# A graph network's last message stage: two of six edge tiles picked on TensorE, with one-hot comparisons up to five chunks wide

## The chip, the cores and the metric

The kernel runs as one program on one core of a Trainium2 chip. Its time is the device time of one execution in microseconds (us), measured from outside; lower is better. A profiled execution, taken separately, shows what each engine did: TensorE (PE, with its weight loads as PEld), VectorE (DVE), ScalarE (ACT), GpSimd (POOL), SyncE (SP) and the DMA queues.

## What is computed

Four graph layers run one after another over 3125 nodes of 64 features and 103125 edges. The edges are sorted by their target node. Each layer normalises the node rows, passes messages along the edges and adds its result to the rows. The change touches the fourth layer:

```python
def _L3_gnn_ref(hid, edge_feat, src, dst, W1, b1, W2, b2):
    edge_in = jnp.concatenate([edge_feat, hid[src]], axis=1)
    msg = jax.nn.relu(edge_in @ W1 + b1)
    msg_sum = jax.ops.segment_sum(msg, dst, num_segments=N_NODES)
    cnt = jax.ops.segment_sum(jnp.ones((msg.shape[0],), dtype=msg.dtype), dst, num_segments=N_NODES)
    reduced = msg_sum / jnp.maximum(cnt, 1.0)[:, None]
    node_in = jnp.concatenate([reduced, hid], axis=1)
    return jax.nn.relu(node_in @ W2 + b2)
```

The product with W1 splits in two: the part on the node rows (`hid @ W1[64:] + b1`) is computed once for each node, and each edge then needs the row of its source node out of that table.

## The kernel before

The kernel is written as stages, each a block that all engines enter and leave together. The order within an engine is written out by hand; engines wait for one another on semaphores. The stages that matter here are `stage_attend_tables` (it prepares tables for the third layer and also holds, on POOL, three additions over all node rows), `stage_attend` (the third layer), `stage_nodes` (it writes the table of node rows, `g_t`, to HBM), `stage_messages` (the fourth layer's edges) and `stage_output`.

`stage_messages` cuts the edges into 403 tiles (T1) of 256 edges (TE), as two halves of 128. A tile needs the table row of each edge's source, 256 rows of 64. There are two ways to get them:

- Fetched tiles: POOL issues two indirect DMAs a tile (L2056), each gathering 128 rows out of `g_t` into one of eight buffers `G`. TensorE multiplies the edge features with the weights (L2088), VectorE adds the gathered rows to the product (L2186), and ScalarE applies the ReLU (L2131) and puts the result into `M`.
- Tiles picked on TensorE (`on_pe`): in groups of GP = 7 tiles, the last two of a group. The whole table lies in SBUF as 25 chunks (NCH) of 128 rows, each value as two 16 bit halves. For the 512 edges of the pair of tiles VectorE makes, for each chunk, a 128x512 one-hot matrix in f16 (L2192): it compares the edges' source numbers, centred and less the partition number (`key`), with the chunk's constant. TensorE multiplies the chunk with its one-hot (L2095) and sums all 25 in one bank, ScalarE copies the sum (L2122), and two short products (L2085) add it to the tile's own product (L2082). Such a chain has 25 one-hots and is worked off some steps ahead of its two tiles; `chunks_of_step` says which chunks belong to which step, and VectorE makes them two steps ahead of TensorE.

The key of a chain is loaded by SP from `src` (L2046): 512 source numbers of 32 bits, repeated to all 128 partitions, one chain ahead into one of two buffers. ScalarE turns them into f16 and subtracts the partition number (L2117). SP's other loads in this stage are the edge features, up to eight tiles ahead (L2041). One-hots go round 32 buffers (HOT).

At each step TensorE also sums the messages of an earlier tile by target node with a small matrix from ScalarE (L2104, one visit a step; L2137 and L2143 prepare the matrix), and VectorE adds the sum to the accumulator (L2198). There are 451 visits, so 48 steps at the end have a visit and no tile. POOL may run up to eight fetched tiles ahead; TensorE's product of tile t waits for VectorE's addition of tile t - 2. `split`, once at the start of the stage, scales the node table and cuts it into two halves (L2171, a flat 1600 columns; L2173, a cast whose target is 25 rows of 64 with gaps; L2174).

In `stage_attend_tables` POOL works through two memsets (L1397, L1399), an iota (L1401), an all-reduce (L1404) and three additions (L1407 to L1411).

Of the kernel before, what the change touches and what calls it, by code (L numbers as in the profile page):

```python
# [8 lines left out]
F16 = mybir.dt.float16  # L9
BF16 = mybir.dt.bfloat16  # L10
I32 = mybir.dt.int32
I16 = mybir.dt.int16
ALU = mybir.AluOpType
# [4 lines left out]
P = 128  # L18
# [1288 lines left out]

CENTER = NODES // 2
AG = 16
AHOT = 8  # L1310
# [43 lines left out]

def stage_attend_tables(nc, m, keep, s_in, x_out, q_out, w_in, w1, w2, w3, bp, bb2, b3, g2, b2, b1, x_t, q_t):

    with ExitStack() as ctx:
# [10 lines left out]
        pair_w, rows, cols = keep["pair_w"], keep["rows"], keep["cols"]  # L1368
        s_wt = sem("at_wt"); s_u = sem("at_u"); s_wo = sem("at_wo"); s_zero = sem("at_zero")
        turned = sem("at_turned"); copied = sem("at_copied"); q_done = sem("at_q_done"); q_ready = sem("at_q")  # L1370
        x_done = sem("at_x"); x_taken0 = sem("at_xs0"); x_taken1 = sem("at_xs1")
# [4 lines left out]
        @block.sync  # L1376
        def _(sp):
            sp.dma_start(x_t.rearrange("a p d -> p a d"), hn).then_inc(x_out, 16)
            for i, row in enumerate((bp, bb2, b3)):
                sp.dma_start(rows[:, i * D:(i + 1) * D], row.partition_broadcast(P)).then_inc(w_in, 16)  # L1380
            sp.wait_ge(s_zero, 1)
            for half in range(2):
                part = slice(half * D, (half + 1) * D)
                for i, w in enumerate((w1, w2, w3)):
                    sp.dma_start(pair_w[part, i * P + half * D:i * P + (half + 1) * D], w).then_inc(w_in, 16)
                for i, col in enumerate((g2, b2, b1)):
                    sp.dma_start(cols[part, i:i + 1], col.unsqueeze(1)).then_inc(w_in, 16)
            for g in range(NG):
                sp.wait_ge(x_taken0, g + 1)
                sp.wait_ge(x_taken1, g + 1)  # L1390
                j = slice(2 * GROUP * g, 2 * GROUP * g + 2 * len(chunks(g)))
                sp.dma_start(q_t[j, :, :].rearrange("j p n -> p j n"), q_all[:, j, :]).then_inc(q_out, 16)
            sp.wait_ge(w_in, WEIGHTS_IN)

        @block.gpsimd
        def _(po):
# [4 lines left out]
            po.iota(downI, pattern=[[0, 1]], base=-CENTER, channel_multiplier=-1).then_inc(s_zero, 1)  # L1401
            po.wait_ge(s_zero, 3)
            po.wait_ge(m.max_in, 6)
            po.partition_all_reduce(gall, gm, P, bass.bass_isa.ReduceOp.max).then_inc(m.max_out, 1)  # L1404
# [42 lines left out]
        @block.scalar  # L1447
        def _(act):
            act.wait_ge(s_zero, 2)

# [512 lines left out]

GP = 7
HOT = 32

# [16 lines left out]
def chunks_of_step(i):  # L1983

    return [(q, a) for q, t in enumerate(chains()) for u in range(GP) if i == t - 5 + u for a in range(u * NCH // GP, (u + 1) * NCH // GP)]


def stage_messages(nc, m, keep, w1, w_out, b_out, o_in, ef_t, src, g_t):

    with ExitStack() as ctx:  # L1990
# [15 lines left out]
        comb = take(D // 2).bitcast(F16)  # L2006
        hot = [take(TE).bitcast(F16) for _ in range(HOT)]
        keyI = [take(2 * TE).bitcast(I32) for _ in range(2)]
        key = [take(TE).bitcast(F16) for _ in range(2)]
        hT = [take(TE).bitcast(F16) for _ in range(2)]  # L2010
        down, downI = take(1), m.colsN[:, 7, 0:1].bitcast(I32)
        gmax, gtop, one_row = take(1), take(1, 1), take(P, 1)
# [11 lines left out]
        acc_ready = sem("ms_acc")  # L2024
        key_ready, hot_ready, hot_used, h_copied = m.key_ready, m.hot_ready, m.hot_used, m.h_copied
        Q0, N0 = len(PICKS), NCH * len(PICKS)
# [4 lines left out]
        def _(sp):  # L2031
# [3 lines left out]
            for t in range(T1):  # L2035
# [6 lines left out]
                if t % GP == 0 and on_pe(t + 2 * GP - 2):  # L2042
                    q = chains().index(t + GP)
                    wait(sp, key_ready, Q0 + q - 1)
                    edges = src[(t + 2 * GP - 2) * TE:(t + 2 * GP) * TE]
                    sp.dma_start(keyI[q % 2], edges.partition_broadcast(P)).then_inc(m.landed_q[q % 2], 16)  # L2046

# [13 lines left out]
        def _(pe):  # L2061
# [7 lines left out]
            for i in range(V2 + 2):  # L2069
# [19 lines left out]
                for q, a in chunks_of_step(i):  # L2089
                    n = q * NCH + a  # L2090
                    if a == 0:
                        pe.wait_ge(s_max, 5)
                        wait(pe, h_copied, Q0 + q - 1)
                    pe.wait_ge(hot_ready, N0 + n + 1)
                    pe.matmul(psH[q % 2], table[:, a, :, :].rearrange("p s d -> p (s d)"), hot[n % HOT],  # L2095
                              start=(a == 0), stop=(a == NCH - 1)).then_inc(hot_used, 1)
# [12 lines left out]
        def _(act):  # L2109
            act.wait_ge(init, 1)  # L2110
            for i in range(-2, V2):
                t = i
                if t % GP == 0 and on_pe(t + 2 * GP - 2):
                    q = chains().index(t + GP)
                    act.wait_ge(m.landed_q[q % 2], -(-(V2 - q % 2) // R) * 16 + 16 * (q // 2 + 1))
                    wait(act, hot_ready, N0 + NCH * (q - 1))
                    nc.scalar.activation(key[q % 2], keyI[q % 2], ACT.Identity, bias=down).then_inc(key_ready, 1)  # L2117
                if on_pe(t + 2) and t % GP == GP - 4:
# [27 lines left out]
        def _(dve):  # L2146
            chain = m.dve_step.on(dve)
            dve.tensor_copy(down, downI)
            dve.memset(w_e, 0.0)
# [26 lines left out]
            for i in range(-1, V2 + 3):  # L2176
                if i == 3:
                    split()
                t = i
                if 0 <= t < T1 and not on_pe(t):  # L2180
# [5 lines left out]
                    dve.tensor_tensor(T[n % 4], psM[t % 2], G[n % R], ALU.add).then_inc(added, 1)  # L2186
                for q, a in chunks_of_step(i + 2):
                    n = q * NCH + a
                    if a == 0:
                        dve.wait_ge(key_ready, Q0 + q + 1)  # L2190
                    wait(dve, hot_used, N0 + n - HOT + 1 if n >= HOT else 0)
                    dve.tensor_scalar(hot[n % HOT], key[q % 2], float(P * a - CENTER), None, ALU.is_equal).then_inc(hot_ready, 1)  # L2192
                v = i - 3
# [92 lines left out]
def build(nc, last0, last, x, src, dst, edges, ea, ea_t, ef, L0_gnn_W, L0_gnn_b, L1_gnn_W1, L1_gnn_b1, L1_gnn_W2, L1_gnn_b2, L1_gnn_W3,  # L2286
# [4 lines left out]
    with ExitStack() as ctx:  # L2291
# [8 lines left out]
        q_t = scratch("q_table", [JPAD, P, P])  # L2300
        g_t = scratch("message_table", [NCH, P, D])
        xv = x.rearrange("(a p) d -> p a d", p=P)
        keep = dict(acc=m.big[:, 0:JPAD * XW].rearrange("p (j c) -> p j c", j=JPAD),
# [13 lines left out]
        stage_attend_tables(nc, m, keep, at_in, x_out, q_out, w_in, L2_gnn_W1, L2_gnn_W2, L3_gnn_W1[D:, :], L2_gnn_bp, L2_gnn_b2, L3_gnn_b1,  # L2317
                            L2_gnn_ln2_g, L2_gnn_ln2_b, L2_gnn_b1, x_t, q_t)
        stage_attend(nc, m, keep, x_out, q_out, ea, ea_t, src, x_t, q_t)
        stage_nodes(nc, m, keep, g_t)  # L2320
        stage_messages(nc, m, keep, L3_gnn_W1[0:D, :], L3_gnn_W2, L3_gnn_b2, o_in, ef, src, g_t)
        stage_output(nc, m, keep, o_in, out)

# [38 lines left out]
```

## Time and profile before

| what | value |
|---|---|
| median of three runs | 3280.72 us (3280.54 to 3282.99) |
| the profiled execution, time | 3279.44 us |
| the profiled execution, span from first to last instruction | 3277.7 us |
| mean granted TensorE clock | 0.936 |
| busy in the span: PE, DVE, ACT, POOL | 2690.8, 2185.7, 1623.1, 1599.0 us |
| POOL's gathers in the message stage (L2056) | 582, busy 607.6 us |
| one-hots of the message stage (L2192) | 1400, busy 348.3 us |

In the views below, a row of a timeline gives start and duration in us, the engine, the line of the kernel, the operation with its target and source, and how many instructions were merged; in square brackets stands how long the engine was idle before, and what ended that. "issue" means that nothing which the profile shows was waited for. A row of a grouped view gives busy time in us and the mean of one instruction in ns, then the idle time ahead of the group and what ended it.

### The profile page before, as it was taken

The numbers are of one execution on the slowest core, as the hardware profiler recorded it, in microseconds if no ns is written. First come the engines' busy times: TensorE is split into PE (matmuls) and PEld (weight loads), VectorE is DVE, ScalarE is ACT, GpSimd is POOL, SyncE is SP. The second block draws the span as 40 slices with busy tenths as digits, with TensorE's granted clock in tenths as the row PEclk, the third lists the DMA queues.
The fourth block names the chain that finished last, engine by engine and source line by source line (L and its number), as shares of the span: only waits on it lengthen the run. The fifth ranks groups of instructions, "written<-read, shape, count | busy, mean of one in ns | idle before, by whom it ended". The sixth has DMA issues, their size and how long they took to land. (4 is left out here: it accounts for less than half of the span.)

```text
span 3277.7 us, 70668 instructions
## 1 busy us (share of the span) xinstructions
PE 2690.8 (82%) x18331; PEld 1814.9 (55%) x18331; DVE 2185.7 (67%) x7716; ACT 1623.1 (50%) x4731; POOL 1599.0 (49%) x1644
## 2 busy tenths in 40 slices
PE   2777777799996799488888889889868888888888
PEld 1566665455553344267777777777844444444446
DVE  6999997566665224567777777777875555565652
ACT  1788886133332000145555555555655555555555
POOL 2122221144442000277777777776047777777770
PEclk7999999899998899789999999999979999999995
DMA  1222222256558766234334334333123333333320
GB/s 37 79 89 89 91 89 72 70 191 202 196 196 320 301 241 240 75 77 85 81 80 85 80 82 85 81 80 73 29 57 79 79 79 79 80 78 79 80 69 13
DMA packets 412218, 349.46 MB, mean 107 GB/s; under 512 B 174824, under 2 KB 342984, under 8 KB 411880
## 3 DMA queue, kind: packets, MB, share of 16 engines
q1 hardware_dynamic: 360296, 286.03, 27.9%
q0 software_dynamic: 42176, 44.91, 7.5%
q10 hardware_dynamic: 9408, 14.34, 1.2%
q8 instruction: 173, 2.83, 0.4%
q14 instruction: 165, 1.35, 0.1%
HBM read 259.07 MB, written 86.00 MB: 105 GB/s over the span
## 5 line engine op out<-in xcount | busy, mean ns | idle before, releaser
L1579 POOL DMA_INDIRECT big<-row_table,src x710 | 674.9, 951 | 217.1 <-issue 172.9
L2056 POOL DMA_INDIRECT big<-message_table,src x582 | 607.6, 1044 | 240.8 <-issue 172.2
L507 PE MATMUL banks<-work 128*128 128x226 f16 x1197 | 311.5, 260 | 104.9 <-DVE work L473 45.1
L2095 PE MATMUL banks<-big 128*128 128x512 f16 x1400 | 373.7, 385 | 7.7 <-DVE big L2174 7.6
L2192 DVE TENSOR_SCALAR big<-big 128x512 f16<-128x512 f16 x1400 | 348.3, 306 | 27.9 <-ACT big L2117 27.7
L899 PE MATMUL banks<-big,work 128*128 128x512 f16 (+1 forms) x1750 | 347.0, 356 | 17.0 <-DVE work L1041 17.0
L964 POOL TENSOR_TENSOR work<-work 128x400 f16<-128x400 f32 x196 | 180.2, 945 | 275.5 <-DVE work L1033 217.8
L1622 PE MATMUL banks<-big 97*128 x902 | 303.9, 420 | 0.7
L1724 DVE TENSOR_REDUCE big<-banks 128x1 f32<-128x256 f32 x451 | 190.3, 422 | 171.1 <-PE banks L1622 157.0
L508 PE MATMUL banks<-work 128*128 128x200 f16 x1197 | 299.8, 250 | 0.0
L509 PE MATMUL banks<-work 128*128 128x200 f16 x1197 | 297.8, 249 | 0.0
L450 POOL COPY work<-work 128x100 f16<-128x100 f16 x120 | 97.8, 821 | 369.0 <-DVE work L473 349.9
L2186 DVE TENSOR_TENSOR big<-banks,big 128x128 f32<-128x128 f32 x291 | 83.9, 288 | 289.5 <-issue 172.3
L1665 ACT ACTIVATE big<-big 128x1 f32<-128x1 f32 x451 | 91.6, 203 | 349.0 <-DVE big L1735 341.4
L2137 ACT ACTIVATE big<-iotaH,rel 128x64 f32<-128x64 f16 x902 | 258.9, 335 | 5.2 <-DVE big L2151 3.6
L899 PEld LDWEIGHTS banks<-big,work 128*128 128x128 f16 x1750 | 156.9, 101 | 186.1 <-DVE work L1041 17.3
L2104 PEld LDWEIGHTS banks<-big 128*64 128x64 f32 x1804 | 152.7, 147 | 193.3 <-issue 192.3
L2131 ACT ACTIVATE big<-big 128x128 f32<-128x128 f32 x291 | 90.0, 309 | 333.6 <-DVE big L2186 323.9
L1115 PE MATMUL banks<-big,work 128*128 128x512 f16 x900 | 203.9, 388 | 56.4 <-DVE work L1199 52.3
L2104 PE MATMUL banks<-big 128*64 x1804 | 217.2, 247 | 22.1 <-issue 11.3
L1605 PE MATMUL banks<-ident,big 128*97 128x128 f32 x710 | 145.8, 288 | 100.6 <-issue 68.8
L928 ACT CAST work<-work 128x400 f16<-128x400 f32 x196 | 101.1, 525 | 236.3 <-DMA work<-weights_dense 235.0
(372 smaller groups left out, 6298.0 us busy)
## 6 DMA issues: line engine op xcount, KB each, us to landing
big<-weights_halves SPq DMA_DIRECT2D x10, 6400.0 KB, 24.2
weights_dense<-work SPq DMA_DIRECT2D x196, 200.0 KB, 1.9
work<-weights_dense SPq DMA_DIRECT2D x196, 200.0 KB, 2.7
weights_halves<-work SPq DMA_DIRECT2D x98, 400.0 KB, 2.7
big<-q_table SPq DMA_DIRECT2D x451, 64.0 KB
big<-in_ef SPq DMA_DIRECT2D x403, 64.0 KB
big<-in_src SPq DMA_DIRECT2D x56, 256.0 KB
big<-in_ea SPq DMA_DIRECT2D x403, 32.0 KB
```

What stands on the lines that cost most here:

```text
L507: pe.matmul(to(CW, CW + CAW), rows[:, 0, t, :], cols[:, t, :], start=False, stop=True, skip_group_check=True)
L508: pe.matmul(to(0, CW), rows[:, 1, t, :], cols[:, t, 0:CW], start=False, stop=True, skip_group_check=True)
L509: pe.matmul(to(0, CW), rows[:, 2, t, :], cols[:, t, 0:CW], start=False, stop=True, skip_group_check=True).then_inc(vis_done, 1)
L899: ins = pe.matmul(m.PB[c % 4][:, 0:width(c)], z[k][:, a, :, :], m.counts(c)[:, a, :], start=(a == 0), stop=(a == NCH - 1))
L1115: pe.matmul(out, z[l % 2][:, a, :, :], weights[:, :, s, a * BP:(a + 1) * BP], start=(a == 0 and s == 0), stop=False)
L1579: po.indirect_dma_start(rows[:, t % RT, s, 0:D], None, x_t.rearrange("a p c -> (a p) c"), bass.IndirectOffsetOnAxis(ap=m.src2[:, s, t:t + ...
L1622: pe.matmul(psS[v % 3], qT[v % R][0:XW, :], XF[0:XW, bass.ds(slot, 1), :].rearrange("p t e -> p (t e)"), start=False, stop=True).then_inc( ...
L2056: po.indirect_dma_start(G[n % R][:, s, :], None, g_t.rearrange("a p c -> (a p) c"), bass.IndirectOffsetOnAxis(ap=m.src2[:, s, t:t + 1], ax ...
L2095: pe.matmul(psH[q % 2], table[:, a, :, :].rearrange("p s d -> p (s d)"), hot[n % HOT], start=(a == 0), stop=(a == NCH - 1)).then_inc(hot_u ...
L2104: ins = pe.matmul(psA[v % 4], oh[v % 4][:, s, :], M[:, bass.ds(slot, 1), s, :].rearrange("p t c -> p (t c)"), start=(s == 0), stop=(s == 1))
L2137: ins = nc.scalar.activation(away[v % 2][:, s, :], m.iotaH[:, 0:BD], ACT.Abs, bias=m.rel2[:, s, v:v + 1], scale=-1.0)
L2192: dve.tensor_scalar(hot[n % HOT], key[q % 2], float(P * a - CENTER), None, ALU.is_equal).then_inc(hot_ready, 1)
```

## The change

Three things change together. The groups become six tiles in place of seven, still with the last two picked on TensorE, so a larger part of the tiles goes that way. One-hots are made up to five chunks at a time: each chain of 25 chunks is cut into batches of 5, 4, 5, 3, 4 and 4 chunks (`BATCHES`), one VectorE instruction each, into one buffer that holds a whole chain. For that the instruction reads n rows of keys, row k already less 128 k, and compares all with one number a partition (`place`), where the chunk's constant stood as an immediate. The rows lie at a pitch of 514 elements (`KEY_ROW`), the target is one run of n x 512.

The keys come from a table in HBM (`keys_t`: five shifted copies of all source numbers in f16) in place of a conversion by ScalarE. `stage_attend_tables` makes that table: ScalarE's queue loads `src`, POOL computes the five shifted copies, SP stores them. In the message stage SP loads five rows of 512 f16 numbers for each chain, repeated to all partitions, and waits for one-hots of an earlier chain where it waited for a conversion; VectorE waits for the load. `split` moves one iteration ahead.

```diff
+SHIFTS = 5
@@ stage_attend_tables
+        s_keys = sem("at_keys")
+        srcI = take(EPAD // P).bitcast(I32)
+        shifted = take(SHIFTS * EPAD // P // 2).bitcast(F16).rearrange("p (k f) -> p k f", k=SHIFTS)
@@ its SP queue, in the loop over the q_table stores
+                if g == NG // 2:
+                    sp.wait_ge(s_keys, 1)
+                    sp.dma_start(keys_t.rearrange("k (p f) -> p k f", p=P), shifted).then_inc(m.first_landed[1], 16)
+            sp.wait_ge(m.first_landed[1], 32)
@@ its POOL queue, after the iota and ahead of the all-reduce
+            po.wait_ge(m.first_landed[0], 32)
+            for n in range(SHIFTS):
+                ins = po.tensor_scalar(shifted[:, n, :], srcI, float(-CENTER - P * n), None, ALU.add)
+            ins.then_inc(s_keys, 1)
@@ its ACT queue, first
+            act.dma_start(srcI, src.rearrange("(p f) -> p f", p=P)).then_inc(m.first_landed[0], 16)
@@ stage_messages
-GP = 7
-HOT = 32
+GP = 6
+BATCHES = ((0, 5), (5, 4), (9, 5), (14, 3), (17, 4), (21, 4))
+KEY_ROW = 2 * TE + 2
+def batch_of_step(i):
+    return [(q,) + BATCHES[i - t + GP - 1] for q, t in enumerate(chains()) if 0 <= i - t + GP - 1 < GP]
-        hot = [take(TE).bitcast(F16) for _ in range(HOT)]
-        keyI = [take(2 * TE).bitcast(I32) for _ in range(2)]
-        key = [take(TE).bitcast(F16) for _ in range(2)]
+        hot = take(NCH * TE).bitcast(F16)
+        key = [take(SHIFTS * KEY_ROW // 2).bitcast(F16).rearrange("p (k e) -> p k e", k=SHIFTS)[:, :, 0:2 * TE] for _ in range(2)]
+        place = take(len(BATCHES))
@@ SP
-                    wait(sp, key_ready, Q0 + q - 1)
-                    edges = src[(t + 2 * GP - 2) * TE:(t + 2 * GP) * TE]
-                    sp.dma_start(keyI[q % 2], edges.partition_broadcast(P)).then_inc(m.landed_q[q % 2], 16)
+                    if q == 0:
+                        sp.wait_ge(m.first_landed[1], 32)
+                    if q >= 2:
+                        sp.wait_ge(hot_ready, N0 + NCH * (q - 1))
+                    edges = keys_t[:, (t + 2 * GP - 2) * TE:(t + 2 * GP) * TE]
+                    sp.dma_start(key[q % 2], edges.partition_broadcast(P)).then_inc(m.landed_q[q % 2], 16)
@@ ACT
-                if t % GP == 0 and on_pe(t + 2 * GP - 2):
-                    q = chains().index(t + GP)
-                    act.wait_ge(m.landed_q[q % 2], -(-(V2 - q % 2) // R) * 16 + 16 * (q // 2 + 1))
-                    wait(act, hot_ready, N0 + NCH * (q - 1))
-                    nc.scalar.activation(key[q % 2], keyI[q % 2], ACT.Identity, bias=down).then_inc(key_ready, 1)
@@ DVE
-            dve.tensor_copy(down, downI)
+            for b, (a, _) in enumerate(BATCHES):
+                dve.tensor_scalar(place[:, b:b + 1], downI, -1.0, float(P * a - 2 * CENTER), ALU.mult, ALU.add)
-                if i == 3:
+                if i == 2:
                     split()
-                for q, a in chunks_of_step(i + 2):
-                    n = q * NCH + a
+                for q, a, n in batch_of_step(i + 2):
                     if a == 0:
-                        dve.wait_ge(key_ready, Q0 + q + 1)
-                    wait(dve, hot_used, N0 + n - HOT + 1 if n >= HOT else 0)
-                    dve.tensor_scalar(hot[n % HOT], key[q % 2], float(P * a - CENTER), None, ALU.is_equal).then_inc(hot_ready, 1)
+                        dve.wait_ge(m.landed_q[q % 2], -(-(V2 - q % 2) // R) * 16 + 16 * (q // 2 + 1))
+                    if q:
+                        dve.wait_ge(hot_used, N0 + NCH * (q - 1) + a + n)
+                    dve.tensor_scalar(hot[:, 2 * TE * a:2 * TE * (a + n)], key[q % 2][:, 0:n, :], place[:, BATCHES.index((a, n)):BATCHES.index((a, n)) + 1],
+                                      None, ALU.is_equal).then_inc(hot_ready, n)
```

TensorE's products read the one-hot of chunk a at `hot[:, 2 * TE * a:2 * TE * (a + 1)]`; they are otherwise as they were.

## Rows read from the trace of the kernel before

**Rows 1.** The page's second part: POOL's busy tenths in 40 slices of 82 us.

```profile
POOL 2122221144442000277777777776047777777770
```

**Rows 2.** One line's own view, L2056: ns min/median/max, first and last start us.

```profile
L2056 POOL DMA_INDIRECT big<-message_table,src x582: 940/944/2165, 2415.7 to 3199.4; - x194
```

**Rows 3.** Grouped instructions, 2300 to 3278 us: busy us, mean ns, idle before.

```profile
L2056 POOL DMA_INDIRECT big<-message_table,src x582 | 607.6, 1044 | 240.8 <-issue 172.2 <-POOLq L1756 63.7 <-DVE big L2186 4.9
...
L2192 DVE TENSOR_SCALAR big<-big 128x512 f16<-128x512 f16 x1400 | 348.3, 306 | 27.9 <-ACT big L2117 27.7
...
L2198 DVE TENSOR_TENSOR big<-big,banks 64x65 f32 x451 | 92.8, 206 | 32.9 <-PE banks L2104 28.0 <-DVE big L2198 3.0 <-issue 1.1
...
L2186 DVE TENSOR_TENSOR big<-banks,big 128x128 f32<-128x128 f32 x291 | 83.9, 288 | 289.5 <-issue 172.3 <-PE banks L2088 80.3 <-DMA big<-message_table,src 34.1
...
L2117 ACT ACTIVATE big<-big 128x512 f16<-128x512 int32 x56 | 39.9, 713 | 5.1 <-DMA big<-in_src 5.1
...
L2085 PE MATMUL banks<-big 128*128 128x64 f16 x224 | 25.5, 197 | 0.0
```

**Rows 4.** Busy us by stretch: PE, PEld, DVE, ACT, POOL, clock, DMA share, GB/s.

```profile
2650.00:2750.00 100.00, 87.26 (x533) 48.27 (x531) 60.19 (x280) 58.40 (x227) 77.58 (x74) 0.97 0.34 79
```

**Rows 5.** Timeline of POOL, two gathers that follow one another.

```profile
2814.12 0.94 POOL L2056 DMA_INDIRECT big<-message_table,src  x1 [0.30 <-issue]
2815.37 1.80 POOL L2056 DMA_INDIRECT big<-message_table,src  x1 [0.30 <-issue]
```

**Rows 6.** Timeline of VectorE beside these two gathers.

```profile
2814.18 0.29 DVE L2186 TENSOR_TENSOR big<-banks,big 128x128 f32<-128x128 f32 x1 [1.18 <-issue]
...
2815.23 0.88 DVE L2192 TENSOR_SCALAR big<-big 128x512 f16<-128x512 f16 x4
...
2816.17 0.88 DVE L2192 TENSOR_SCALAR big<-big 128x512 f16<-128x512 f16 x4
```

**Rows 7.** Timeline of POOL while the table is split.

```profile
2428.24 1.47 POOL L2056 DMA_INDIRECT big<-message_table,src  x1 [0.30 <-issue]
2430.02 0.94 POOL L2056 DMA_INDIRECT big<-message_table,src  x1 [0.31 <-issue]
2431.27 2.17 POOL L2056 DMA_INDIRECT big<-message_table,src  x1 [0.30 <-issue]
```

**Rows 8.** Timeline of VectorE in the same stretch.

```profile
2427.85 1.05 DVE L2171 TENSOR_SCALAR big<-big,scales 128x1600 f32<-128x1600 f32 x1
2428.93 1.82 DVE L2173 CAST big<-big 128x1600 f16<-128x1600 f32 x1
```

**Rows 9.** Grouped instructions of VectorE, shapes kept apart, whole span.

```profile
L473 DVE TENSOR_TENSOR work<-work 128x1280 f16<-128x1280 f16 x240 | 186.1, 815 | 0.0
...
L470 DVE TENSOR_TENSOR work<-iotaH,work 128x260 f16<-128x260 f16 x120 | 34.2, 285 | 0.0
```

**Rows 10.** Timeline of TensorE's matmuls, some steps of the message stage.

```profile
2805.22 0.49 PE L2088 MATMUL banks<-big 128*128 128x128 f32 x2
...
2806.87 0.49 PE L2088 MATMUL banks<-big 128*128 128x128 f32 x2
...
2808.31 0.49 PE L2088 MATMUL banks<-big 128*128 128x128 f32 x2
...
2812.03 0.46 PE L2082 MATMUL banks<-big 128*128 128x128 f32 x2 [0.55 <-issue]
...
2814.57 0.46 PE L2082 MATMUL banks<-big 128*128 128x128 f32 x2 [0.78 <-issue]
```

**Rows 11.** Timeline of POOL in the stage ahead of the attention.

```profile
1347.11 5.43 POOL L1399 MEMSET big<- 32x6400 f32 x1
...
1374.36 3.54 POOL L1407 TENSOR_TENSOR work<-work 128x1600 f32<-128x1600 f32 x1 [7.17 <-issue]
...
1381.62 3.55 POOL L1411 TENSOR_TENSOR work<-work 128x1600 f32<-128x1600 f32 x1
1386.13 1.19 POOL L1579 DMA_INDIRECT big<-row_table,src  x1 [0.96 <-POOLq L1357]
```

More of the change, by code:

```diff
@@ L1352, in gathers_before, with stage_attend_tables @@
     return -(-(len(FETCHED) - n % R) // R) * 16
-def stage_attend_tables(nc, m, keep, s_in, x_out, q_out, w_in, w1, w2, w3, bp, bb2, b3, g2, b2, b1, x_t, q_t):
+def stage_attend_tables(nc, m, keep, s_in, x_out, q_out, w_in, w1, w2, w3, bp, bb2, b3, g2, b2, b1, x_t, q_t, src, keys_t):
     with ExitStack() as ctx:
@@ L1983, in chunks_of_step, with stage_messages @@
 def chunks_of_step(i):
-    return [(q, a) for q, t in enumerate(chains()) for u in range(GP) if i == t - 5 + u for a in range(u * NCH // GP, (u + 1) * NCH // GP)]
-def stage_messages(nc, m, keep, w1, w_out, b_out, o_in, ef_t, src, g_t):
+    return [(q, a) for q, t in enumerate(chains()) for u in range(GP) if i == t - GP + 1 + u for a in range(u * NCH // GP, (u + 1) * NCH // GP)]
+def batch_of_step(i):
+    return [(q,) + BATCHES[i - t + GP - 1] for q, t in enumerate(chains()) if 0 <= i - t + GP - 1 < GP]
+def stage_messages(nc, m, keep, w1, w_out, b_out, o_in, ef_t, keys_t, g_t):
     with ExitStack() as ctx:
@@ L2006, in stage_messages @@
         comb = take(D // 2).bitcast(F16)
-        hot = [take(TE).bitcast(F16) for _ in range(HOT)]
-        keyI = [take(2 * TE).bitcast(I32) for _ in range(2)]
-        key = [take(TE).bitcast(F16) for _ in range(2)]
+        hot = take(NCH * TE).bitcast(F16)
+        key = [take(SHIFTS * KEY_ROW // 2).bitcast(F16).rearrange("p (k e) -> p k e", k=SHIFTS)[:, :, 0:2 * TE] for _ in range(2)]
+        place = take(len(BATCHES))
         hT = [take(TE).bitcast(F16) for _ in range(2)]
-        down, downI = take(1), m.colsN[:, 7, 0:1].bitcast(I32)
+        downI = m.colsN[:, 7, 0:1].bitcast(I32)
         gmax, gtop, one_row = take(1), take(1, 1), take(P, 1)
@@ L2024, in stage_messages @@
         acc_ready = sem("ms_acc")
-        key_ready, hot_ready, hot_used, h_copied = m.key_ready, m.hot_ready, m.hot_used, m.h_copied
+        hot_ready, hot_used, h_copied = m.hot_ready, m.hot_used, m.h_copied
         Q0, N0 = len(PICKS), NCH * len(PICKS)
@@ L2094, in _ @@
                     pe.wait_ge(hot_ready, N0 + n + 1)
-                    pe.matmul(psH[q % 2], table[:, a, :, :].rearrange("p s d -> p (s d)"), hot[n % HOT],
+                    pe.matmul(psH[q % 2], table[:, a, :, :].rearrange("p s d -> p (s d)"), hot[:, 2 * TE * a:2 * TE * (a + 1)],
                               start=(a == 0), stop=(a == NCH - 1)).then_inc(hot_used, 1)
@@ L2301, in build @@
         g_t = scratch("message_table", [NCH, P, D])
+        keys_t = nc.dram_tensor("shifted_keys", [SHIFTS, EPAD], F16, kind="Internal").ap()
         xv = x.rearrange("(a p) d -> p a d", p=P)
@@ L2317, in build @@
         stage_attend_tables(nc, m, keep, at_in, x_out, q_out, w_in, L2_gnn_W1, L2_gnn_W2, L3_gnn_W1[D:, :], L2_gnn_bp, L2_gnn_b2, L3_gnn_b1,
-                            L2_gnn_ln2_g, L2_gnn_ln2_b, L2_gnn_b1, x_t, q_t)
+                            L2_gnn_ln2_g, L2_gnn_ln2_b, L2_gnn_b1, x_t, q_t, src, keys_t)
         stage_attend(nc, m, keep, x_out, q_out, ea, ea_t, src, x_t, q_t)
         stage_nodes(nc, m, keep, g_t)
-        stage_messages(nc, m, keep, L3_gnn_W1[0:D, :], L3_gnn_W2, L3_gnn_b2, o_in, ef, src, g_t)
+        stage_messages(nc, m, keep, L3_gnn_W1[0:D, :], L3_gnn_W2, L3_gnn_b2, o_in, ef, keys_t, g_t)
         stage_output(nc, m, keep, o_in, out)
```

## The prediction, made before the change was run

> **What bounds the kernel now.** I read the page's 40 slices first: GpSimd (POOL) is at 7 tenths in every slice of the last stage but one, the messages [rows 1], and only the gaps between its gathers keep it from 10. The line's own view then says that all 582 gathers of that stage run from 2415.7 to 3199.4 us [rows 2]. With the last one's 0.94 us that is 784.7 us, and the reader should see that this is the stage: a gather of 0.94 us and a gap of 0.30 us, so 1.247 us a pitch, one behind another. 582 x 1.247 is 725.8 us; the 58.9 us that remain are gathers that lasted longer than 0.94 (their busy time, 607.6 us, less 582 x 0.943 is the same 58.8) [rows 3]. TensorE is next: 87.3 of 100 us busy in a middle window against 77.6 for POOL, which with its gaps is full [rows 4]. VectorE has 60 and ScalarE 58. So the stage goes at the pace of the gathers, and TensorE is close behind. Nothing else runs meanwhile, so each us of the gather train is a us of the kernel. Behind it come the visits without a tile and the output stage, which the change leaves alone.
>
> **What makes a gather late.** Twice in the trace this can be read off. At 2815.37 a gather lasts 1.80 us in place of 0.94; VectorE ran two groups of four one-hots beside it, and the gather ends 0.12 us after the second group [rows 5, 6]. While the table is split, a gather that starts within the flat 128x1600 scaling (1.05 us, so two elements a cycle) lasts 1.47; the next one lies under the cast of 25 rows of 64, of the same size but 1.82 us long, and lasts 0.94, its undisturbed time [rows 7, 8]. So a fast VectorE operation holds GpSimd's gather up, and one whose outermost count is odd (25) is slower and does not. 25 one-hots of 0.22 us a group of seven tiles cost 58.8/56 = 1.05 us of gather; If a gather needed a port at two moments (its start and near its end, as in these rows) and met the one-hots at random, each would cost its chance to be met (2 x 0.22 / 1.247) times the mean remainder (0.11): 25 x 0.22 x 0.22 / 1.247 = 0.97. So that formula fits this kernel.
>
> **The change, part by part.**
> *Gathers.* Two of six tiles in place of two of seven on TensorE: 66 chains of six (tiles 6 to 401), 132 tiles in place of 112, so 271 gathered tiles, 542 gathers in place of 582. 40 x 1.247 = 49.9 us go, on the path.
>
> *One-hots.* 1400 operations of 512 columns become 396: each chain has widths 5, 4, 5, 3, 4, 4. The source is n rows of 512 at a pitch of 514, the target one run of n x 512. For n = 4 both outermost counts are even; for 5 and 3 the source's is odd and unlike the target's. An even one moves 4096 bytes a partition; the flat scaling moved 6400 in 1.05 us [rows 8], which gives 0.67 us. Its bounds are 0.22 (no longer than one one-hot) and 0.88 (as four now) [rows 6]. Each of the three even ones meets a gather at 0.67 x 0.67 / 1.247 = 0.36 us, or 0.24 when the 0.12 that the gather would have spent anyway is taken off; I take 0.30, 0.90 a chain (bounds 0, as the 25-row cast cost, and 2.0, each hit in full). The odd ones I take to cost gathers nothing, as the cast did. Their own length: all-16-bit two-input operations of 260 and 1280 columns took 0.285 and 0.815 [rows 9], 0.52 ns a column, so 2560 columns take 1.48 us and 1536 0.95; at the cast's 1.14 ns a column [rows 8] they would be 2.9 and 1.75. I take the first, since those rows are all of 16 bit as the one-hot is. VectorE then has 2 x 1.48 + 0.95 + 3 x 0.67 = 5.9 us of one-hots a chain, 6.2 now (348.3/56), beside four adds of 0.29 and 6.7 visits of 0.21 [rows 3]: 8.5 us. No bound. The scalar read from a column in place of a constant is in every estimate's margin.
>
> The Trainium skill (Vector Engine (DVE) Microarchitecture Reference, 5.1) states that both ports serve one tensor only if the outermost counts of source and target are even, or odd and equal, and that 16-bit operands without that still go in pairs. The 25-row cast agrees on the first half, no row here shows the second. By that rule both rivals below on the odd widths fall away; a width of five would last about 1.4 us (an estimate from that page's two elements a cycle at 0.96 GHz), and the sum stays.
>
> *TensorE.* Its free-running steps start at 2805.22, 2806.87, 2808.31: 1.65 with four chunks, 1.44 with three [rows 10], so 0.21 a chunk and 0.81 for the rest. The two products of a TensorE tile add 25.5/56 = 0.46 a chain at most [rows 3]. A chain of six: 6 x 0.81 + 25 x 0.21 + 0.46 = 10.6 us.
>
> *The chain of six:* POOL 8 x 1.247 + 0.90 = 10.88 us, above TensorE's 10.6. 66 x 10.88 = 718.1; 14 gathers lie outside chains (tiles 0 to 5 and 402), 17.5; the split costs 1.8 as now (0.53 + 1.23 [rows 7]). 737.4 in place of 784.7: **47.3 us less**. The last chain's TensorE tiles come just ahead of tile 402, so TensorE is about one step behind there: +2 (0 to 3).
>
> *Keys.* ScalarE loses 56 conversions of 0.71 us [rows 3] with their waits; it was never the bound, so nothing. SP now sends 640 KB a chain in place of 256 and waits for the one-hots of two chains before; behind that wait stand the edge-feature loads, eight tiles ahead (some 14 us), and the one-hots of the chain are needed six steps (10 us) after the issue. VectorE now waits itself for the landing, and the adds of later tiles stand behind that wait. The stage moves 79 GB/s at a DMA share of 0.34 [rows 4]; 384 KB more a chain of 10.9 us is 35 GB/s more, a share near 0.5, so I take nothing; if the cover fails, each us over the ten is paid in that chain. Six small operations in place of one ahead of the start cost VectorE 0.8 us, while POOL has sixteen gathers to run; the split one iteration earlier, and the first one-hots' wait for their keys, lie under the same cover.
>
> *The table of keys.* In the stage before the attention POOL ends last: three operations of 3.5 us, the last ending at 1385.17, and the next stage's first gather follows on POOL 0.96 us later [rows 11]. Five conversions of 806 columns go in ahead. Rates: 0.85 ns a column for the memset of 6400 in 5.43 us, 2.2 for the 1600 with two inputs in 3.54 [rows 11]; five times 0.7 to 1.8 is 3.4 to 9 us; with 1.2 us each I take **+6**. POOL's 7 us pauses ahead of some of these operations [rows 11] may come once more: up to 17 in all. The 1 MB store and SP's waits for it end some 10 us before POOL does, and ScalarE's load is issued while ScalarE waits for POOL anyway.
>
> Sum: -47.3 + 6 + 2 = -39.3. The profiled execution took 3279.44 us (1.7 around its span of 3277.7), 1.3 below the median of 3280.72; 3279.44 - 39.3 = **3240**.
>
> **Rivals.**
> *TensorE takes over:* it pauses twice a chain ahead of its own tiles (0.55 and 0.78 [rows 10]). VectorE's add ahead of the second had itself waited 1.18 us [rows 6] with nothing to do, for a gather as the gathers' pace tells, which speaks for those pauses being POOL's; if half stays, a chain is 10.6 + 0.66 = 11.2, 66 x 11.2 + 19.3 = 758.5, -26.2 + 8: 3261.
> *Odd widths at one element a cycle:* VectorE 2 x 2.9 + 1.75 + 2.0 + 2.6 = 12.1 a chain, less some 0.4 of overlap, 11.7; 66 x 11.7 + 19.3 = 791.5, +6.8 + 8: 3294. For it: the only odd row shown goes at that rate. Against: it read 32 bit.
> *Odd widths stay on the fast path (the other side, slower):* lengths 0.84 and 0.50 by the same scaling, all six hold POOL: by the formula 1.67 to 2.4 us a chain, 2.04 taken. 66 x 12.0 + 19.3 = 811, +26.6 + 8: 3314. It decides from 1.5 us a chain on. For it: the target's run is even, and whether source rows with a gap of two columns are seen as odd is nowhere shown. Against: the 25-row cast, whose target had gaps as well. Here belongs a rule of the Trainium skill (SBUF - State Buffer, Who interferes with whom): a two-port operation keeps GpSimd out for its whole length, so wide ones are worse than many short ones. Rows 5 and 6 agree, with a gather held across four one-hots; by it the price of this rival would not fall.
> *A thinner cover* (a 7 us pause on POOL, keys that land late): 3250 to 3262.
>
> **Chances.** Forecast 0.62, TensorE 0.13, thin cover 0.06, one element a cycle 0.07, fast path 0.12. The forecast's own range is 3215 (no loss, TensorE's floor of 10.6) to 3262. The range to hold 8 in 10 leaves out the fast path and most of the one-element case, but reaches to where that begins: 3212 to 3284. A measurement tells 0.2% (6.6 us) from no change: faster 0.79, same 0.05, slower 0.16.
>
> **What would show it.** Right: 542 gathers at 0.94 with a mean near 1.06, chains of 10.9 us, odd one-hots 1.4 to 1.6 us with gathers of 0.94 beside them, even ones near 0.7, TensorE over 92% busy, the attention starting 6 us later. Wrong: odd one-hots of 0.8 or of 2.9 us, TensorE pausing while gathers lie landed, waits of VectorE for keys.

## The result, and the profile after

The changed kernel takes 3221.6 us in the median (3204.97 to 3231.87), beside 3280.76 (3276.01 to 3285.14) for the kernel before on the same chip: a ratio of 0.9816, with an interval from 0.9793 to 0.984. It is 59 us faster, where 39 were forecast. The execution that was profiled took 3236.1 us (span 3234.3), longer than any of those timed. So by this one profile the gain is 43 us, and the rest of the 59 has to be found in another.

The line's own view of the gathers (L2056 before, L2078 after), the two busy rows of POOL (the 40 slices and the grouped line), and the one-hots of VectorE with their shapes kept apart (count, busy us, mean ns, idle before):

```profile
L2078 POOL DMA_INDIRECT big<-message_table,src x542: 940/944/2420, 2432.8 to 3155.7; - x181
...
POOL 2222221044444000167777777777207777777770
...
L2078 POOL DMA_INDIRECT big<-message_table,src x542 | 558.9, 1031 | 229.2 <-issue 156.7
...
L2210 DVE TENSOR_SCALAR big<-big 128x2560 f16<-128x2560 f16 x132 | 202.4, 1534 | 0.2
L2210 DVE TENSOR_SCALAR big<-big 128x2048 f16<-128x2048 f16 x198 | 151.0, 763 | 0.1
L2210 DVE TENSOR_SCALAR big<-big 128x1536 f16<-128x1536 f16 x66 | 65.8, 996 | 0.0
```

The train of gathers is 722.9 us long from first start to last start, and 783.7 before [rows 2]: 60.8 us less. POOL still shows 7 tenths there [rows 1]. Gathers beyond their undisturbed 0.943 us cost 558.9 - 542 x 0.943 = 47.8 us, where it was 58.8 [rows 3]; a chain of six tiles loses 0.72 us, a chain of seven lost 1.05. The one-hots last 1.53, 0.76 and 1.00 us for widths of 5, 4 and 3.

What the odd widths (5 and 3 chunks) and the even one (4) do to gathers is seen in two timelines, first POOL and then VectorE, each around 2507 and around 2757 us:

```profile
2506.59 1.23 POOL L2078 DMA_INDIRECT big<-message_table,src  x1 [0.31 <-DVE big L2204]
2508.12 0.94 POOL L2078 DMA_INDIRECT big<-message_table,src  x1 [0.30 <-issue]
...
2756.74 2.11 POOL L2078 DMA_INDIRECT big<-message_table,src  x1 [0.30 <-DVE big L2204]
2759.16 0.94 POOL L2078 DMA_INDIRECT big<-message_table,src  x1 [0.31 <-issue]
```

```profile
2506.95 0.74 DVE L2210 TENSOR_SCALAR big<-big 128x2048 f16<-128x2048 f16 x1
2507.75 1.53 DVE L2210 TENSOR_SCALAR big<-big 128x2560 f16<-128x2560 f16 x1
...
2756.49 0.74 DVE L2210 TENSOR_SCALAR big<-big 128x2048 f16<-128x2048 f16 x1
2757.28 0.75 DVE L2210 TENSOR_SCALAR big<-big 128x2048 f16<-128x2048 f16 x1
2758.08 1.54 DVE L2210 TENSOR_SCALAR big<-big 128x2560 f16<-128x2560 f16 x1
```

The gather of 2508.12 lies wholly under a five-wide one-hot and lasts its 0.94 us. The one of 2756.74 meets two even ones in a row and lasts 2.11: it ends 0.82 us after the second. Over the stage, 163 gathers that lay under five-wide one-hots alone lost nothing (0.944 us each, 0.1 us over in all).

The chains of this profile come in two kinds. Where no gather is held long, eight gathers take 10.3 us and TensorE does not pause; elsewhere they take up to 11.5 and TensorE pauses. Two windows show it (busy us of PE, PEld, DVE, ACT, POOL, then clock, DMA share, GB/s):

```profile
2520.00:2620.00 100.00, 100.00 (x632) 55.48 (x630) 75.14 (x156) 63.24 (x245) 76.53 (x78) 1.00 0.55 130
...
2720.00:2820.00 100.00, 94.07 (x577) 50.33 (x575) 68.99 (x144) 57.16 (x225) 77.75 (x74) 0.98 0.47 119
```

Against [rows 4] TensorE has gone from 87 us of 100 to 94 and to 100.

The stage ahead of the attention pays for the key table (timeline of POOL):

```profile
1352.90 5.43 POOL L1407 MEMSET big<- 32x6400 f32 x1
1365.63 0.13 POOL L1409 IOTA colsN<- 128x1 int32 x1 [7.30 <-issue]
1365.86 11.46 POOL L1413 TENSOR_SCALAR big<-big 128x806 f16<-128x806 int32 x5
1383.68 0.38 POOL L1416 PARTITION_ALL_REDUCE colsN<-colsN  x1 [6.37 <-issue]
1391.75 3.54 POOL L1419 TENSOR_TENSOR work<-work 128x1600 f32<-128x1600 f32 x1 [7.69 <-issue]
...
1403.52 1.19 POOL L1592 DMA_INDIRECT big<-row_table,src  x1 [0.97 <-POOLq L1358]
```

From the memset to the first attention gather it is 50.6 us, and 39.0 before [rows 11]: 11.6 more, all of it the five copies (11.46 us, 2.29 each). No pause came on top. The memset itself starts 5.8 us later than before; that moves from one execution to the next (1349.8 in the next profile of the same kernel), and is no cost of the change. The balance of this profile from that memset on: +11.6 here, -0.3 in the attention, -60.8 in the train, and from the last gather's start to the end of the span 78.6 us in place of 78.3: together -49.2. With the 5.8 us it is the 43.4 by which the spans differ.

### The profile page after: what moved, and what is told of

The parts are those of the page before. It is cut to its first block and busy times, and to the rows that moved or that the text cites. A ratio compares the mean times of both kernels' runs of the same rounds, so it can differ in the third digit from the quotient of the medians.

```text
span 3234.3 us, 70442 instructions
## 1 busy us (share of the span) xinstructions
PE 2738.9 (85%) x18621; PEld 1842.4 (57%) x18621; DVE 2243.2 (69%) x6697; ACT 1605.5 (50%) x4685; POOL 1579.7 (49%) x1609
## 5 line engine op out<-in xcount | busy, mean ns | idle before, releaser
L2078 POOL DMA_INDIRECT big<-message_table,src x542 | 558.9, 1031 | 229.2 <-issue 156.7
L2117 PE MATMUL banks<-big 128*128 128x512 f16 x1650 | 427.8, 381 | 18.2 <-DVE big L2210 9.5
L2210 DVE TENSOR_SCALAR big<-big 128x2048 f16<-128x2048 f16 (+2 forms) x396 | 419.2, 1059 | 0.3
L450 POOL COPY work<-work 128x100 f16<-128x100 f16 x120 | 116.8, 982 | 352.8 <-DVE work L473 333.7
L2117 PEld LDWEIGHTS banks<-big 128*128 128x128 f16 x1650 | 151.3, 98 | 130.2 <-DVE big L2210 19.9
```

The costliest lines, as they stand in the source:

```text
L2078: po.indirect_dma_start(G[n % R][:, s, :], None, g_t.rearrange("a p c -> (a p) c"), bass.IndirectOffsetOnAxis(ap=m.src2[:, s, t:t + 1], ax ...
L2210: dve.tensor_scalar(hot[:, 2 * TE * a:2 * TE * (a + n)], key[q % 2][:, 0:n, :], place[:, BATCHES.index((a, n)):BATCHES.index((a, n)) + 1], ...
```

## The experiments

**The kernel again, unchanged.** What makes up the rest of the 59 us: the messages, or the stages before?

```diff
(no edit)
```

> The changed kernel once more, unaltered, to see what moves from one execution to the next (3205 to 3232 us so far, where the kernel before moved by 9). Theory A: how the even one-hots of four chunks fall on the gathers differs from chain to chain and from run to run. In the first profile chains go at 10.28 us while TensorE is 100% busy and at about 10.9 where gathers of 1.9 to 2.4 us recur. Then the gather train of this profile lies between 66 x 10.28 + 19 = 698 and 66 x 11 + 19 = 745 us, differs from the 723.8 of the first, and the difference is in gathers that lie under two one-hots of four chunks. Rival: the earlier stages move (the first profile reached the stage ahead of the attention 5.8 us later than the kernel before); then the train is again 724 within 3 and the start of the stages differs.

Measured 3222.84 us (3210.99 to 3226.96), ratio 0.9828 [0.9816, 0.9841]. Its profile has a span of 3209.2, 25 us below the first one. The gathers' own view and grouped line, a window as above, and steps of TensorE (L2104 is the product of a tile picked on TensorE, L2110 that of a fetched one; the first and the last are a chain apart):

```profile
L2078 POOL DMA_INDIRECT big<-message_table,src x542: 941/947/2157, 2430.8 to 3127.6; - x181
...
L2078 POOL DMA_INDIRECT big<-message_table,src x542 | 532.9, 983 | 229.4 <-issue 150.9
...
2720.00:2820.00 100.00, 100.00 (x636) 55.82 (x637) 75.83 (x156) 63.33 (x244) 76.22 (x79) 1.00 0.50 129
...
2701.39 0.49 PE L2104 MATMUL banks<-big 128*128 128x128 f32 x2
...
2703.10 0.49 PE L2104 MATMUL banks<-big 128*128 128x128 f32 x2
...
2706.69 0.49 PE L2110 MATMUL banks<-big 128*128 128x128 f32 x2
...
2708.35 0.49 PE L2110 MATMUL banks<-big 128*128 128x128 f32 x2
...
2711.66 0.49 PE L2104 MATMUL banks<-big 128*128 128x128 f32 x2
```

The train is 26.1 us shorter than in the first profile (696.8 against 722.9), while the first attention gather comes only 3.6 earlier (1399.88). So it is the messages. Here TensorE is full in every window from 2500 to 3100 us and the whole stage goes at its pace, 10.28 us a chain: 66 x 10.28 and some 19 us outside chains are the 697.7 (the train with its last gather). The gathers lose 532.9 - 542 x 0.943 = 532.9 - 511.1 = 21.8 us, 0.33 a chain, and that is just what 10.28 us leaves beside eight pitches of 1.243. From the first message gather to the end of the span this execution takes 778.4 us, the first profile 801.5, and before it was 862.0.

**Odd rows that touch.** Without the gap of two columns between the rows of the key table, the five source rows are one run, as in the target.

```diff
-KEY_ROW = 2 * TE + 2
+KEY_ROW = 2 * TE
```

> Key rows at a pitch of 512 in place of 514, so that the n rows touch; nothing else differs. Theory A (the odd row count, seen because rows do not touch, keeps the widths 5 and 3 off the fast path and so off GpSimd's port): the rows may now be taken as one run, the one-hots of five chunks fall from 1.53 to 0.8 to 0.9 us and hold gathers up; loss 1.7 to 2.4 us a chain in place of 0.72, the gather train 66 x 12 + 19 = 810 against 724, 3300 us (3270 to 3330). Rival (the count of rows decides, touching or not): 1.53 us as before, 3221 us. Rival (wide one-hots gain by themselves and the port is of no account): 0.85 us one-hots and 3205 or less, as VectorE gets 2.5 us a chain back.

Measured 3303.59 us (3299.89 to 3310.38), ratio 1.0075 [1.0062, 1.0088]. One-hots by shape, and the gathers:

```profile
L2210 DVE TENSOR_SCALAR big<-big 128x2560 f16<-128x2560 f16 x132 | 117.4, 890 | 0.3 <-issue 0.2
L2210 DVE TENSOR_SCALAR big<-big 128x1536 f16<-128x1536 f16 x66 | 39.9, 604 | 0.0
...
L2078 POOL DMA_INDIRECT big<-message_table,src x542 | 634.4, 1171 | 229.0 <-issue 157.6
```

VectorE's operations become shorter (1.53 to 0.89 us, 1.00 to 0.60) and the kernel becomes 81 us longer than the unchanged repeat above (3222.84), measured against the same runs of the kernel before. Gathers now lose 634.4 - 511.1 = 123 us, 1.87 a chain. The two columns decide the sign of the whole change.

**TensorE's larger share alone.** The kernel before, with chains of six in place of seven, its 512-column one-hots kept.

```diff
-GP = 7
+GP = 6
...
-                if i == 3:
+                if i == 2:
```

> The kernel before with groups of six tiles alone: one-hots stay 512 wide, keys are converted by ScalarE, no table of keys (the split comes one iteration earlier, as it must). Theory A: POOL bound, 8 x 1.247 + 1.05 = 11.0 us a chain, 66 x 11.0 + 19 = 747 us of gathers against 784.7, so 3280 - 37 = 3243 us. Rival (the larger share of TensorE tiles gains only with the wide one-hots, as VectorE or the port is the bound without them): within 10 us of 3280. Rival (the wide one-hots are of no use): 3215 or less, since the table costs 11.6 us.

Measured 3292.65 us (3289.56 to 3302.39), ratio 1.004 [1.0028, 1.0053]: a little slower than before, where a clear gain was expected. Gathers and one-hots:

```profile
L2056 POOL DMA_INDIRECT big<-message_table,src x542 | 631.1, 1164 | 229.5 <-issue 160.0
...
L2192 DVE TENSOR_SCALAR big<-big 128x512 f16<-128x512 f16 x1650 | 390.1, 296 | 95.1 <-ACT big L2117 95.0
```

Forty gathers fewer, yet they lose 120 us, 1.82 a chain in place of 1.05. With 25 one-hots in six steps, every step has four or five of them back to back: groups of at least four rise from 224 to 396, and gathers above 1.5 us from 51 to 107. VectorE's wait for ScalarE's keys also rose, from 28 us [rows 3] to 95. Which of the two brings the gathers under the groups so often was not separated. What is shown is that the larger share gains nothing with these one-hots.

**Seven tiles with the wide one-hots.** The wide one-hots and their key table, without the larger share. A chain then has two even widths in place of three.

```diff
-GP = 6
-BATCHES = ((0, 5), (5, 4), (9, 5), (14, 3), (17, 4), (21, 4))
+GP = 7
+BATCHES = ((0, 5), (5, 3), (8, 4), (12, 3), (15, 4), (19, 3), (22, 3))
```

> The changed kernel with groups of seven tiles as before (batches 5, 3, 4, 3, 4, 3, 3, so two even ones a chain, not side by side); keys still come from the table. Theory A: POOL is the bound again, 10 x 1.247 + 2 x 0.25 = 12.97 us a chain, 56 x 12.97 + 29 = 756 us of gathers against 784 to 785 in the kernel before, so the one-hots alone give 28 us; with the table's 11.6 us 3264 us (3258 to 3272). Rival (the gathers' loss does not come from the form of the one-hots): 1.05 us a chain as before, 785 us, 3292 us in all.

Measured 3260.04 us (3258.6 to 3265.28), ratio 0.9951 [0.9937, 0.9964], as expected.

```profile
L2078 POOL DMA_INDIRECT big<-message_table,src x582 | 577.7, 993 | 241.6 <-issue 168.6
```

The loss falls from 58.8 to 28.9 us (0.5 a chain), and TensorE has 89 us of 100 in the middle: POOL is the bound, as before. The halves alone give +12 and -18 us (the second pays 11.6 for the key table, the first does not); together they give -58. The loss of the narrow one-hots grew with the larger share, to 1.82 us a chain; with the wide ones the same share loses 0.72 and 0.33 in the two profiles.

**Even widths apart.** Is it two even one-hots in a row that cost the long gathers?

```diff
-BATCHES = ((0, 5), (5, 4), (9, 5), (14, 3), (17, 4), (21, 4))
+BATCHES = ((0, 5), (5, 4), (9, 3), (12, 4), (16, 5), (21, 4))
```

> The batches of a chain in the order 5, 4, 3, 4, 5, 4, so that no two of four chunks follow one another; same number of each width but one 5 fewer and... in all two of 5, three of 4, one of 3, as in the changed kernel. Theory A (a gather is held long only where two even one-hots come back to back): the gathers of 1.9 to 2.4 us go, loss 0.3 to 0.5 us a chain in place of 0.72, TensorE is the bound at 10.3 us a chain; 3205 us (3200 to 3212), with less spread between runs. Rival (each even one-hot costs what it costs wherever it stands): 3221 us with the same spread.

Measured 3237.5 us (3234.15 to 3240.2), ratio 0.9866 [0.9852, 0.9881]: not below the changed kernel but 15 us above it.

```profile
L2078 POOL DMA_INDIRECT big<-message_table,src x542 | 566.9, 1046 | 230.1 <-issue 153.0
```

The loss is 55.8 us (0.85 a chain), and 35 gathers last over 1.5 us (25 in the first profile). One half of the theory held: outside the split no gather lasts over 1.72 us, where 18 had lasted 1.9 to 2.4, and of the first profile's 23 over 1.5 us outside the split 22 had met two even ones in a row. But even one-hots that stand apart are met too, one at a time, and in all they cost no less. So pairs make the longest gathers, but taking them apart does not lower the loss, and the forecast fell.

**No even width.** Five one-hots of five chunks a chain; no width is even. The batches are then one fewer than the steps.

```diff
-BATCHES = ((0, 5), (5, 4), (9, 5), (14, 3), (17, 4), (21, 4))
+BATCHES = ((0, 5), (5, 5), (10, 5), (15, 5), (20, 5))
...
-    return [(q,) + BATCHES[i - t + GP - 1] for q, t in enumerate(chains()) if 0 <= i - t + GP - 1 < GP]
+    return [(q,) + BATCHES[i - t + GP - 1] for q, t in enumerate(chains()) if 0 <= i - t + GP - 1 < len(BATCHES)]
```

> The changed kernel with five batches of five chunks (the sixth step of a chain has none), so no one-hot takes the fast path; all else as changed, the copies on POOL again. Theory A: gathers lose nothing to one-hots, POOL needs 8 x 1.247 = 9.98 us a chain and TensorE's 10.28 is the bound in every chain and every run: a gather train of 697 us, 3206 us (3202 to 3212) with less spread than the changed kernel's 27 us. Rival: VectorE with 5 x 1.53 + 1.4 = 9.1 us a chain becomes too full and its adds come late; chains of 10.9 us or more, 3235 us or more.

Measured 3206.98 us (3205.38 to 3212.58), ratio 0.9784 [0.9771, 0.9797]. Grouped lines, a window, and two of POOL's gathers:

```profile
L2078 POOL DMA_INDIRECT big<-message_table,src x542 | 513.2, 947 | 241.0 <-issue 148.0 <-POOLq L1769 65.2 <-DVE big L2204 27.7
...
L2210 DVE TENSOR_SCALAR big<-big 128x2560 f16<-128x2560 f16 x330 | 506.5, 1535 | 1.0 <-DMA big<-shifted_keys 0.6 <-PE banks L2117 0.3
...
2720.00:2820.00 100.00, 100.00 (x637) 55.80 (x636) 88.33 (x147) 63.45 (x244) 74.08 (x79) 1.00 0.51 127
...
2902.71 0.94 POOL L2078 DMA_INDIRECT big<-message_table,src  x1 [0.60 <-DVE big L2204]
...
2912.99 0.94 POOL L2078 DMA_INDIRECT big<-message_table,src  x1 [0.60 <-DVE big L2204]
```

No gather is held by a one-hot any more (the longest under one lasts 0.96 us): the loss is 513.2 - 511.1 = 2.1 us, nearly all of it in two gathers of the split, though VectorE is 88% busy and 490 gathers lie under one-hots. In the first half of the stage eight gathers take 9.99 us; POOL runs ahead of TensorE until no buffer is free, and from then on it waits 0.30 us longer once a chain for an add, and eight gathers take 10.28. From the first message gather to the end this takes 778.9 us, as the second profile of the changed kernel did (778.4): it is TensorE's pace. The forecast of the train itself, 697 us, missed: it is 688.0, as POOL ends ahead of TensorE, and the 9 us come back behind it (90.9 us from the last gather's start to the end). The gain over the kernel before is 71 us where the changed kernel had 59, and five times lie 7 us apart, where the changed kernel's lay 27 apart over eight and 16 over five. That every execution gets to TensorE's pace is read from this profile, the last version's and that spread.

**The key copies on VectorE.** The five conversions move from POOL to VectorE, behind its maximum over the table.

```diff
-            po.wait_ge(m.first_landed[0], 32)
-            for n in range(SHIFTS):
-                ins = po.tensor_scalar(shifted[:, n, :], srcI, float(-CENTER - P * n), None, ALU.add)
-            ins.then_inc(s_keys, 1)
...
+            dve.wait_ge(m.first_landed[0], 32)
+            for n in range(SHIFTS):
+                ins = dve.tensor_scalar(shifted[:, n, :], srcI, float(-CENTER - P * n), None, ALU.add)
+            ins.then_inc(s_keys, 1)
```

> The changed kernel with the five shifted copies of the keys made by VectorE in place of POOL, in the stage ahead of the attention, where VectorE waits 4.6 us for TensorE. Theory A: POOL ends last in that stage, and the copies are 11.5 us of its chain; the first gather of the attention comes 39.5 us after the stage's first instruction in place of 51, and the kernel takes 3222 - 11.6 = 3211 us (3195 to 3220, as the message stage varies). Rival (POOL's pauses of 7 us are loads that the copies had covered, or the store of the table is what ends last): the stage gets less than 4 us shorter, 3218 or more.

Measured 3206.2 us (3195.41 to 3218.38), ratio 0.9785 [0.9759, 0.9811]. The timeline of POOL and, last, of VectorE:

```profile
1350.30 5.43 POOL L1407 MEMSET big<- 32x6400 f32 x1
1363.07 0.13 POOL L1409 IOTA colsN<- 128x1 int32 x1 [7.34 <-issue]
1369.18 0.38 POOL L1412 PARTITION_ALL_REDUCE colsN<-colsN  x1 [5.98 <-issue]
...
1388.27 1.19 POOL L1592 DMA_INDIRECT big<-row_table,src  x1 [0.97 <-POOLq L1358]
...
1355.31 2.80 DVE L1492 TENSOR_SCALAR big<-big 128x806 f16<-128x806 int32 x5 [1.37 <-DMA big<-in_src]
```

From the memset to the first attention gather it is 38.0 us, 12.6 less than in the changed kernel and 1.0 less than before it: the whole price of the table is gone. VectorE takes 0.56 us a copy, and the stage does not end later for it. The kernel's time alone would not show this: its executions lie 23 us apart, as the message stage still varies (in this profile the gathers lose 0.46 us a chain).

**Both.** All odd, and the copies on VectorE.

```diff
(the two edits above together)
```

> Both: five batches of five, and the copies of the keys on VectorE. Theory A: the two add up, 3206 - 11.6 = 3194 us (3190 to 3201), 2.6% under the kernel before. Rival: as with the parts; if only one of them holds, 3206 to 3225 us.

Measured 3195.71 us (3192.18 to 3198.98), ratio 0.9747 [0.9733, 0.976], the best version here: 83 us below the kernel before. Its train is as in the version with no even width, from 2416.6, and from the first message gather to the end it takes 778.4 us.

## Why the prediction held, and where it missed

- **The sign and the mechanism held.** Odd widths cost gathers nothing (163 gathers, 0.1 us in all; 490 with no even width, 0.2), and even ones do. The forecast lengths of 1.48, 0.95 and 0.67 us were 1.53, 1.00 and 0.76. A five-wide one-hot took 1.53 us for 2560 columns, 0.60 ns a column, where the cast of 25 rows took 1.14. By the rule of the Trainium skill (Vector Engine (DVE) Microarchitecture Reference, 5.1) that the prediction weighed, an odd outermost count in the source beside an even one in the target does not get both ports, but 16-bit operands still go in pairs; the trace agrees. Without the gap the same five rows took 0.89 us and held gathers, as an even width does.
- **What its reading of the split left out.** The prediction took the slow, odd cast as harmless and a fast operation as the one that holds a gather. The third gather of [rows 7], of 2.17 us, lies under an operation that is as slow as the cast, on the same 25 rows, but reads two inputs from SBUF (the line below), and ends 0.82 us after it. So length alone does not tell who holds a gather up; the one-hots, with one input, are not touched by this.

```profile
2430.79 1.83 DVE L2174 TENSOR_TENSOR big<-big 128x1600 f16<-128x1600 f32 x1
```

- **The step that missed is the even one-hot's price**, 0.30 us each or 0.90 a chain. It was 0.72 in the first profile and 0.33 in the second, and the median lies between them: 59 us gained, not 39. In the terms of the sum, the gather train became 60.8 and 86.9 us shorter, for 47.3 forecast. The formula of a chance meeting was fitted to one kernel. It fails with the same one-hots in six steps (1.82 a chain where it gives the old 1.05), and one price does not fit the changed kernel's widths, which lose 0.33, 0.72 and, in another order, 0.85. The two moments that the prediction supposed do show. In the five profiles with both odd and even widths and the gap, a gather that starts 0.15 us or more into a single even one-hot ends 0.80 to 0.83 us after it, and one that meets it 0.2 to 0.4 us after its own start ends 0.12 us after it. Somewhat later in the gather it is VectorE that is held. In the second profile 68 of 198 even one-hots last over 0.80 us, and all of these start 0.48 to 0.69 us into a gather. The view shows one of them, between the gather that holds it and the next one, which it holds. So the price depends on where the two stand to each other, and in the second profile they stand alike in nearly every chain. That the executions of one kernel differ by 27 us was not foreseen.

```profile
2705.55 0.90 DVE L2210 TENSOR_SCALAR big<-big 128x2048 f16<-128x2048 f16 x1
...
2704.99 0.94 POOL L2078 DMA_INDIRECT big<-message_table,src  x1 [0.30 <-issue]
2706.24 1.02 POOL L2078 DMA_INDIRECT big<-message_table,src  x1 [0.30 <-issue]
```

- **TensorE's floor was mis-sized**, 10.6 us a chain for 10.28. The term too large is the 0.46 for the two short products: with four chunks a TensorE tile's step takes 1.71 us (2701.39 to 2703.10) and a fetched tile's 1.66 (2706.69 to 2708.35), so they add 0.1 a chain. So the rival in which TensorE takes over was priced on the wrong side: it did take over, in the second profile from end to end, without the pauses that the rival charged to it, and that is the fast case. The forecast's lower end of 3215 is that floor with the table at its low bound of 3.4 and no tail; with the +6 and +2 of the sum the floor gives 3222. The fastest execution took 3204.97.
- **The key table was mis-sized**: +11.6 for +6, since a copy takes 2.29 us on POOL and not 1.2 (the upper bound of 1.8 was too low as well). The further pause feared there did not come. Moving the copies shows the term by itself.
- **The tail**, +2, was 0.3 in the first profile. In the second, where TensorE is the bound, it is 81.6 us in place of 78.3, 3.3 more.
- **The cover held**: VectorE is idle at most 1.0 us ahead of all its five-wide one-hots, the first of each chain among them, in a whole stage, and the DMA share of 0.5 is as estimated.
- **The other rivals.** One element a cycle fell with the first one-hot of 1.53 us. The fast path was forecast at 3314 with 2.04 us a chain, and with the gap taken out it measured 3304 with 1.87: a true danger that two columns avert. The Trainium skill (SBUF — State Buffer, Who interferes with whom) tells of an exclusive lock on the ports that VectorE and GpSimd share, and the gather of 2.11 us under two even one-hots agrees. That wide fast operations are worse than many short ones, as the prediction drew from it, no run bears out: six wide ones lost 1.87 us a chain, 25 short ones 1.82.

What stays open is what puts an execution of the changed kernel into the 10.28 us rhythm or out of it. Separating the even widths did not settle it; with no even width both profiles keep TensorE's pace to the end (778.9 and 778.4 us).

## What to carry to other kernels

Where GpSimd's transfers set the pace, look at what VectorE does beside them, and choose shapes by whom they hold up and not by their own length: the slower one-hots made the faster kernel. Price the two engines' loads together before moving work between them, since the larger TensorE share was worth nothing until the one-hots were changed. Where executions of one kernel spread, profile it twice, and compare the stage with its next bound (here 778 us at TensorE's pace).

## What was not expected of the hardware

- A gap of two columns between rows of 512 in the source alone makes a five-row comparison 1.53 us in place of 0.89, and takes it out of the gathers' way.
- Five copies of 128x806 from int32 to f16 take 11.46 us on GpSimd (2.84 ns a column) and 2.80 on VectorE. No run had VectorE idle beside them, but the last four take 2.23 us each in three profiles in which VectorE's operations of 0.7 us fall on them differently, so nothing in the traces tells of a hold.
- The same one-hots of 512 columns, 1650 in place of 1400 and in six steps a chain in place of seven, lengthen a train of fewer gathers: 120 us of loss in place of 59.
- The hold goes both ways: an even one-hot of 0.74 us lasts up to 0.98 when it starts 0.48 to 0.69 us into a gather.
